# Half-height pairs in the array for the last low-weight products of an up projection

## The edit

The product of w1l with sB covered all 128 partitions: low weights by high slots in the upper half, low weights by low slots in the lower. Now only low weights by high slots is made, over 64 partitions. For the gate tile (c = 1) partitions 0 to 63 are used, for the value tile (c = 0) partitions 64 to 127, where a new tile sBh holds the high part of the slots; both stand behind the eight other products of the step. ScalarE writes the high part into sB (upper half) and sBh (lower half) with two instructions instead of one. Each of the two last matmuls raises `u_mm`, so its waits count by two.

```diff
@@ -1171,6 +1171,7 @@
     sB = sb("sB", [P, E2, ROWS], F32R)
+    sBh = sb("sBh", [P, E2, ROWS], F32R)
@@ -1463,8 +1464,8 @@
                 mm(out, wh[:, 0, c, cols], sAl[:, e, :], start=False, stop=False)
                 mm(out, wl[:, 0, c, cols], sAh[:, e, :], start=False, stop=False)
                 mm(out, wh[:, 1, c, cols], sB[:, e, :], start=False, stop=False)
-                ins = mm(out, wl[:, 1, c, cols], sB[:, e, :], start=False, stop=True)
-            ins.then_inc(u_mm, 1)
+            mm(bank[2 + n % 2][:, :], wl[0:DB, 1, 1, cols], sB[0:DB, e, :], start=False, stop=True).then_inc(u_mm, 1)
+            mm(bank[n % 2][:, :], wl[DB:P, 1, 0, cols], sBh[DB:P, e, :], start=False, stop=True).then_inc(u_mm, 1)
@@ -1613,7 +1614,7 @@
-            lo, hi = (slice(0, P), sAh) if c == 0 else (slice(DB, P), sB)
+            lo, hi = (slice(0, P), sAh) if c == 0 else (slice(DB, P), sBh)
@@ -1701,7 +1702,7 @@
             if exists(16 * k + 2 * (j - 2) + 1):
-                act.wait_ge(u_mm, 16 * k + 2 * (j - 2) + 2)
+                act.wait_ge(u_mm, 2 * (16 * k + 2 * (j - 2) + 2))
@@ -1745,8 +1746,10 @@
             act.wait_ge(s2_mm, 2 * NQ * f + i + 1)
-            f_((sB if c else sAh)[:, :, P * q:P * (q + 1)].rearrange("p e (j n) -> p j e n", j=4),
-               bank[S2_BANKS[i % 4]][:, :].rearrange("p (j e n) -> p j e n", j=4, e=E2), ACT.Copy).then_inc(s2_hi, 1)
+            for rows, dst in ((slice(0, DB), sB), (slice(DB, P), sBh)) if c else ((slice(0, P), sAh),):
+                ins = f_(dst[rows, :, P * q:P * (q + 1)].rearrange("p e (j n) -> p j e n", j=4),
+                         bank[S2_BANKS[i % 4]][rows, :].rearrange("p (j e n) -> p j e n", j=4, e=E2), ACT.Copy)
+            ins.then_inc(s2_hi, 1)
@@ -1756,7 +1759,7 @@
             i = 16 * k + n
-            act.wait_ge(u_mm, i + 1)
+            act.wait_ge(u_mm, 2 * (i + 1))
```

## The program it belongs to

```python
u = jnp.einsum('bGkemd,kedh->bGkemh', slots2, w1) + b1[None, None, :, :, None, :]
v, gate = jnp.split(u, 2, axis=-1)
act = v * jax.nn.gelu(gate)
o = jnp.einsum('bGkemh,kehd->bGkemd', act, w2) + b2[None, None, :, :, None, :]
```

## Baseline

| | before |
|---|---|
| median of 3 runs | 1587.32 us (1587.21 to 1588.31) |
| the profiled execution: its time, its span | 1581.98 us, 1580.2 us |
| TensorE matmul busy in the span (PE) | 1352.2 us, 86%, 9528 instructions |
| TensorE weight loads (PEld) | 1084.8 us, 69% |
| VectorE (DVE) | 900.6 us, 57% |
| ScalarE (ACT) | 699.6 us, 44% |
| GpSimd (POOL) | 425.4 us, 27% |
| the five products of an up tile, L1462 to L1466 | 256 each; mean 444, 395, 395, 395, 394 ns |

### One profiled run, no edit

One profiled execution on the slowest core, in us unless ns is written; L12 is line 12 of the kernel. 1 busy time (PEld: TensorE's weight loads), 2 busy tenths in 40 slices (PEclk: granted clock), 3 DMA queues, 4 the chain that ended last, 5 costly groups with the idle time before them and its releaser, 6 DMA issues. The chain is left out here.

```text
span 1580.2 us, 26815 instructions
## 1 busy us (share of the span) xinstructions
PE 1352.2 (86%) x9528; PEld 1084.8 (69%) x9528; DVE 900.6 (57%) x1847; ACT 699.6 (44%) x1480; POOL 425.4 (27%) x343
## 2 busy tenths in 40 slices
PE   4389999999788884789999999999999999999744
PEld 2266666666566662678978878878788788887633
DVE  7637777777765553554655556547546565473234
ACT  5365655555344443253544444445444445443100
POOL 3504433444432221122222132222132321222100
PEclk7599999999999996699999999999999999999977
DMA  2000000000012225032342522523525325226887
GB/s 38 0 1 22 21 22 21 11 21 21 21 71 107 108 107 172 0 96 81 111 134 72 161 75 80 151 80 87 152 74 148 96 71 165 79 78 202 241 265 256
DMA packets 150887, 146.95 MB, mean 93 GB/s; under 512 B 9553, under 2 KB 145842, under 8 KB 150802
## 3 DMA queue, kind: packets, MB, share of 16 engines
q1 hardware_dynamic: 146450, 139.53, 29.3%
q10 hardware_dynamic: 4352, 6.29, 1.1%
HBM read 91.26 MB, written 41.94 MB: 84 GB/s over the span
## 5 line engine op out<-in xcount | busy, mean ns | idle before, releaser
L1804 POOL TENSOR_TENSOR x_w1l<-x_w1r,x_w1h 128x1024 fp32r<-128x1024 f32 x64 | 152.1, 2376 | 401.3 <-ACT x_w1h L1705 401.3
L1765 ACT ACTIVATE x_gl<-pair,x_b1T 128x512 f32<-128x512 f32 x128 | 88.1, 688 | 255.3 <-PE pair L1466 254.4
L1482 PE MATMUL pair<-x_w2r,x_av 128*128 128x192 f32 x1024 | 177.9, 327 | 6.9 <-DVE x_av L1635 6.3
L1482 PEld LDWEIGHTS pair<-x_w2r,x_av 128*128 128x128 f32 x1024 | 167.0, 190 | 15.1 <-DVE x_av L1635 8.0
L1635 DVE SCALAR_TENSOR_TENSOR x_av<-pair,x_b1T,x_gl 128x512 f32<-128x512 f32 x128 | 95.4, 749 | 138.7 <-ACT x_gl L1765 136.7
L1462 PE MATMUL pair<-x_sAh,x_w1h 128*128 128x512 f32 x256 | 113.6, 444 | 11.3 <-POOL x_w1l L1804 7.0
L811 DVE RECIPROCAL a_rden<-a_den 96x512 f32<-96x512 f32 x32 | 107.0, 3343 | 2.7 <-ACT a_den L952 2.7
L1463 PE MATMUL pair<-x_sAl,x_w1h 128*128 128x512 f32 x256 | 101.1, 395 | 0.0
L1464 PE MATMUL pair<-x_sAh,x_w1l 128*128 128x512 f32 x256 | 101.0, 395 | 0.0
L1465 PE MATMUL pair<-x_sB,x_w1h 128*128 128x512 f32 x256 | 101.0, 395 | 0.0
L1466 PE MATMUL pair<-x_sB,x_w1l 128*128 128x512 f32 x256 | 100.8, 394 | 0.0
(11 more groups left out here) (210 smaller groups left out, 2954.8 us busy)
## 6 DMA issues: line engine op xcount, KB each, us to landing
x_w1r<-in_L_ffn_w SPq DMA_DIRECT2D x64, 256.0 KB, 3.2
x_w1r<-in_L_ffn_w SPq DMA_DIRECT2D x128, 128.0 KB, 3.0
yn_d<-a_qp SPq DMA_DIRECT2D x16, 768.0 KB, 3.4
arena<-yn_d SPq DMA_DIRECT2D x16, 768.0 KB, 6.5
x_w2r<-in_L_ffn_w SPq DMA_DIRECT2D x32, 384.0 KB, 3.3
x_oS<-x_os SPq DMA_DIRECT2D x128, 96.0 KB, 2.2
o_d<-x_os SPq DMA_DIRECT2D x64, 192.0 KB, 2.1
c_o2b<-o_d SPq DMA_DIRECT2D x16, 768.0 KB, 10.3
```

The source lines that it names most:

```text
L1482: ins = mm(out, av[:, (NHC * e + h) % (NHC + 2), cols], w2r[e % 2][:, h, :], start=h == 0, stop=h == NHC - 1)
L1804: p.tensor_tensor(w1l[j % 2][:, :, :, :].rearrange("p a c n -> p (a c n)"), w1r[j % 2][:, :, :, :].rearrange("p a c n -> p (a c n)"), w1h[ ...
```

## Timing with the edit

The kernel now needs 0.73% more time.

The changed kernel took 1597.37 us (median of 6 runs, 1592.66 to 1600.45) against 1587.26 us before (6 runs, 1582.44 to 1591.35): the ratio is 1.0073, 95% interval 1.0052 to 1.0093, so it is slower, by less than 1%. Run again on another occasion it took 1598.89 us against 1585.59 us, ratio 1.0077 (1.0051 to 1.0102). The ratios are those on record for the runs compared; they are not quotients of the two medians (that would be 1.0064 here), and the two can differ by 2 us. Where a loss in us is worked out from a ratio, the text says so.

The account below looks back on a forecast made before the run. TensorE was taken to set the pace in the stage of the experts; 1587.3 + 22 (height changes less saved slots) - 4 (idle time) + 2 (split copies) gave about 1607 us, range 1590 to 1616 us.

Parts of the forecast that it names:

- TensorE bounds the stage: Stage of the experts: TensorE sets the pace, busy for 96 of 100 us at the full granted clock.
- the two half-height products run side by side: Up projection: pairs in different rows and banks run together, removing a 0.23 us slot from 128 steps; 29 us could go.
- going to half height and back costs more than the slot saved: Around each step's pair: weight loads no longer hide, so a round trip costs 0.4 us against 0.23 us saved.
- the net term: Each up projection step: round trip less saved slot, +0.17 us, 128 times, about +22 us.
- the 0.4: Round-trip cost in us, read from attention-stage starts 2.77 us apart where the streams alone would take about 2.36 us.
- the 4 us forecast: Stage of the experts: TensorE idle time that is there anyway (4%) takes up 4 us of the added cost.
- The split copies were put at 2 to 3 us: ScalarE: 32 more instructions of about 0.6 us, mostly off the path, add 2 or 3 us.

Follow-up runs that it names:

- the pair alone: Changed kernel with one 128-partition ScalarE copy, the value tile's half-height product reading low slots from sB: 1591.10 us, 1.0039 of the kernel before.
- the split copies alone: Changed kernel with the earlier ten full-height products a step, split copy and sBh kept: 1590.15 us, later 1588.58; ratios to the kernel before 1.0050, 1.0030.

## Review

### Why the prediction came out as it did

The main cause of the measured outcome: the half-height pair saves one slot of 0.23 us in each of 128 steps but costs TensorE 0.32 to 0.34 us for going from full height to half height and back, and the split copies that feed it hold up ScalarE. With the pair alone the kernel was 0.39% slower (6.2 us), with the split copies alone 0.30% and 0.50% slower in two comparisons (4.8 and 7.9 us), with both 0.73% and 0.77%. These us are worked out from the ratios; by the medians they are 5.5 for the pair and 3.0 and 7.0 for the copies.

- That TensorE bounds the stage held, but not fully. With one full-height product a step left out and the copies kept, TensorE's own work in the stage fell by 30 us at full clock against the kernel with the split copies alone, and only 15 us of the time went; 10 us came back as waits on VectorE, GpSimd and ScalarE.
- That the two half-height products run side by side held: they start 0.003 us apart (median), and the kernel takes 19 to 21 us more when both stand in the same rows.
- That going to half height and back costs more than the slot saved held in direction. With the two half-height products apart in the step, and so twice as many changes of height, the kernel took 1662.9 us against 1616.4 with both one after the other in the same rows: 46 us for 128 more round trips, 0.36 us each. TensorE's work grew by 50 us, 0.39 each; waits that became shorter took up 5 us.
- The step that failed is the size of the net term, "+0.4 - 0.23 = +0.17 us, 128 times, about +22 us". In the changed kernel the medians are 0.318 us from the last full-height product to the pair and 0.429 from the pair to the next work, 0.750 with the 0.003 between the two, where three slots are 0.693: 0.06 us net, 7 us in all. Behind that comes the unhidden first load of the next work, which moves its second product back: by 0.04 us for the transposes that stand behind 70 of the 128 pairs, by 0.06 for those behind 14 more, by 0.10 to 0.11 for the other work behind 44, 512-column products or not; about 7 us in all. Added up over the stage with the pair alone the two come to 6 and 7 us, 13 us; TensorE's whole work in that stage grew by 11 us when half the low-clock time is taken off. So the net was 0.09 to 0.11 us a step and the round trip 0.32 to 0.34 us, not 0.40; it comes near 0.39 only where the next load costs the full 0.10. Part of the 0.4 was a reading. It came from a stretch of the attention stage in which 64-row and full-height products alternate, and the sixteen 64-row products of 128 columns there were put at 0.85 us, while they start in pairs 0.112 us apart, 0.90 us for eight pairs. With that the stretch gives 0.36 us. The small rest goes with the cheaper loads ahead of most transposes.
- Idle time took up 4.9 us with the pair alone (31.8 to 26.9 us of waits in the stage), as the 4 us forecast had it.
- The split copies were put at 2 to 3 us and called mostly off the path. Measured by the ratios they cost 5 and 8 us, by the account of the stage 3 to 4; the forecast lies within the interval of one of the two comparisons and outside that of the other, so it was too small, but by how much isn't settled. A copy of 64 partitions by 512 takes 0.59 us, as one of 128 does (0.60), so the next copy in ScalarE's queue comes 0.72 us later, and TensorE waits for that one in each of the seven k that the window covers: 6.8 us for 4.8 between 700 and 1450 us, and 1.9 us on GpSimd's product behind it that had not been there. Ahead of the first step, between 640 and 697 us, the copies alone add 0.9 us of waits on ScalarE's copy of the combination weights (2.1 for 1.2 us).

With the sizes measured, 11 for the pair, 5 taken up and 5 for the copies, the same sum gives 1587 + 11 - 5 + 5 = 1598 us, near the measured 1597; the forecast of 1607 lay 10 us higher. It came as near as that partly by luck: two errors of opposite sign met in it, the pair put 11 us too high and the copies about 3 us too low.

The Trainium skill, TensorEngine Tiling (Array Packing), Key Properties, says that changing the tiling mode drains TensorE, while going to another tile of the same mode doesn't. The trace fits that: from the last full-height product to the pair 0.318 us for 0.231, from the pair to the next work 0.429, and 0.003 us between the two halves; that the array was empty in between isn't shown. The Trainium skill, TensorE: Matmul & The Clock Gate, Measured speedup vs the span model, puts about 4 ns of issue overhead to each further product packed beside the first; here the two of a pair start 3 ns apart.

What stays open: the low clock in the stage was 7 us in the one profile of the kernel before and 10 to 20 in those of the changed kernel, of the pair alone and of the copies alone. Whether the change causes some of that, or it is chance, isn't shown; the same kernel varied by 3 to 4 us between two profiles.

### What to carry to other kernels

One pair of half-height products between full-height ones did not pay: a round trip out of full height and back cost 0.3 to 0.4 us here, more than the 0.23 us that one pair of 512 columns saves. By these numbers two pairs in a row would save 0.46 us for one round trip and so gain a little; that is an estimate, no run here had two. When a price is read from another stage, look at what stands behind it there: the unhidden first load cost 0.10 to 0.11 us ahead of most products and 0.04 to 0.06 us ahead of transposes. And read such a price product by product: a stretch summed with rounded streams gave 0.40 us where its starts give 0.36. And count operand copies by instruction, not by partitions, and by what stands behind them in the same engine's queue.

### What the runs showed of the hardware

- A ScalarE copy from PSUM of 64 partitions by 512 took 592 ns, one of 128 partitions 598 ns.
- Between products of full height and 512 columns the loads were hidden, at 0.231 us a slot. With both half-height products in rows 0 to 63 the load of the second began 0.11 us after the first product did, under its stream; the second product followed by 0.335 us (about 0.10 of it the first one's own unhidden load, an estimate: 0.335 less 0.231) and the next work by 0.323 us. At a change of height no load was hidden, on either side: at the pair of 1029 us the weight loads stood idle for 0.36 us ahead of it and 0.25 us behind it.
- Saving a slot of a busy engine was worth less than its length even at 96% busy: 15 us of 29 here. Waits elsewhere in the same loop grew by 10 us, and the profiled execution spent 31 us at the lower clock instead of 10 to 13.
